# The scan's high weights loaded once a step, its gate and leak in one recurrence, and the output gate ahead of them

### What does this kernel compute?

```
x = x + gated_haar(x, cond)                 # becomes x * (2 + gate)
x = x + moe(x, cond)                        # a shared SwiGLU and 2 of 8 experts
# LSTM over 512 steps
A = x_t @ Wx + b + h @ Wh                   # i, f, o, g
c = sigmoid(f)*c + sigmoid(i)*tanh(g); h = sigmoid(o)*tanh(c); x = x + h
# leaky scan over 512 steps, z_t is x after the LSTM
gate = sigmoid(h @ Wh.T + z_t @ Wz.T + b)
h    = tanh(h * (1 - alpha) + gate * z_t);  x = x + h
```

### Which lines change?

`s_both` holds the two parts of the scan's state side by side. The matmuls with the low weights stay behind the LSTM's i, f and g; those with the high weights take both parts at once and come behind o. One filler piece moves ahead of o. VectorE adds the two sums (`s_sums`), ScalarE's tanh of them goes into `s_turn`, and one `tensor_tensor_scan` per step takes the place of two operations. It runs over pairs: the factors are 0 and tanh, the terms are z and z + leaked, so a pair gives z and then tanh * z + z + leaked, which is twice the state before its tanh. GpSimd makes z + leaked ahead of it. ScalarE's two tanh operations for the next state move to the start of the next step, between the two gelu operations.

```diff
+        s_add = sb("s_add", [P, 2, PART, KD, B, 2])
+        s_turn = sb("s_turn", [P, KD * B, 2])
+        s_links = sb("s_links", [P, KD * B, 2])
+        z_of = [s_add[:, r, :, :, :, 0].rearrange("p t k b -> p k t b") for r in range(2)]
+        s_pre = s_links[:, :, 1].rearrange("p (k b) -> p k b", b=B)
...
# GpSimd
+            def add_leaked(scan):
+                add = s_add[:, scan // PART % 2, scan % PART]
+                pool.wait_ge(z_ready, scan // PART + 1)
+                pool.wait_ge(leaked_ready, scan + 1)
+                pool.tensor_tensor(add[:, :, :, 1], add[:, :, :, 0], leaked[:, :, :], ALU.add).then_inc(add_ready, 1)
...
# ScalarE
+            def next_state(scan):
+                if not 0 <= scan < T:
+                    return
+                act.wait_ge(s_pre_done, scan + 1)
+                if scan < T - 1:
+                    act.activation(s_both[:, (scan + 1) % 2, :, 0, :], s_pre, ACT.Tanh, scale=0.5).then_inc(s_hi_ready, 1)
+                act.activation(s_hist[:, scan // PART % 2, :, scan % PART, :], s_pre, ACT.Tanh, scale=0.5)\
+                   .then_inc(s_hist_ready, 1)
+
             for s in range(BEGIN, END + 1):
+                scan = s - LAG
+                gelu(s, 0)
+                next_state(scan - 1)
                 split_high(s)
-                scan = s - LAG
+                gelu(s, 1)
...
-                if 0 <= scan < T:
-                    act.wait_ge(s_done, scan + 1)
-                    act.activation(s_gate[:, :, :],
-                                   scan_ps[:, :, scan % PART * B:(scan % PART + 1) * B], ACT.Tanh,
-                                   scale=0.5 / SCALE).then_inc(s_sig, 1)
...
                 if 0 <= scan < T:
-                    act.wait_ge(s_pre_done, scan + 1)
-                    if scan < T - 1:
-                        act.activation(s_hi[:, (scan + 1) % 2], s_pre[:, :, :], ACT.Tanh).then_inc(s_hi_ready, 1)
-                    act.activation(s_hist[:, scan // PART % 2, :, scan % PART, :], s_pre[:, :, :], ACT.Tanh)\
-                       .then_inc(s_hist_ready, 1)
+                    act.wait_ge(s_summed, scan + 1)
+                    act.activation(s_turn[:, :, 1], s_sums[:, :], ACT.Tanh, scale=0.5 / SCALE).then_inc(s_sig, 1)
...
# VectorE, behind the LSTM's cell
-                    dve.wait_ge(s_sig, scan + 1)
-                    dve.scalar_tensor_tensor(out=gated[:, :, :], in0=s_gate[:, :, :], scalar=1.0,
-                                             in1=z[:, scan // PART % 2, :, scan % PART, :], op0=ALU.add,
-                                             op1=ALU.mult).then_inc(s_gated, 1)
+                    s_at = scan % PART * B
+                    dve.wait_ge(s_done, scan + 1)
+                    dve.tensor_reduce(s_sums[:, :].rearrange("p (o b) -> p o b", b=B),
+                                      scan_ps[:, :, :, s_at:s_at + B].rearrange("p a o b -> p o b a"), AX.X, ALU.add)\
+                       .then_inc(s_summed, 1)
                 route_step(s)
-                if 0 <= scan < T:
-                    dve.wait_ge(s_gated, scan + 1)
-                    dve.wait_ge(leaked_ready, scan + 1)
-                    dve.scalar_tensor_tensor(out=s_pre[:, :, :], in0=gated[:, :, :], scalar=0.5,
-                                             in1=leaked[:, :, :], op0=ALU.mult, op1=ALU.add).then_inc(s_pre_done, 1)
...
# VectorE, behind h_both's high half and h2
-                    if s < T - 1:
-                        dve.wait_ge(h2_ready, s + 1)
-                        dve.tensor_tensor(h_both[:, (s + 1) % 2, :, 1, :], h_now, h_both[:, (s + 1) % 2, :, 0, :],
-                                          ALU.subtract).then_inc(lo_ready, 1)
+                if 0 <= scan < T:
+                    dve.wait_ge(s_sig, scan + 1)
+                    dve.wait_ge(add_ready, scan + 1)
+                    dve.tensor_tensor_scan(out=s_links[:, :, :].rearrange("p e n -> p (e n)"),
+                                           data0=s_turn[:, :, :].rearrange("p e n -> p (e n)"),
+                                           data1=s_add[:, scan // PART % 2, scan % PART].rearrange("p k b n -> p (k b n)"),
+                                           initial=0.0, op0=ALU.mult, op1=ALU.add).then_inc(s_pre_done, 1)
+                if 0 <= s < T - 1:
+                    dve.wait_ge(h2_ready, s + 1)
+                    dve.tensor_tensor(h_both[:, (s + 1) % 2, :, 1, :], h_now, h_both[:, (s + 1) % 2, :, 0, :],
+                                      ALU.subtract).then_inc(lo_ready, 1)
...
# TensorE, behind the LSTM's i, f and g
                     pe.wait_ge(s_hi_ready, scan + 1)
                     for o in range(KD):
                         for k in range(KD):
-                            for w in leak_p:
-                                add(scan_ps[:, o, s_at:s_at + B], w[:, k, P * o:P * (o + 1)], s_hi[:, scan % 2, k, :])
-                    pe.wait_ge(s_lo_ready, scan + 1)
-                    for o in range(KD):
-                        for k in range(KD):
-                            ins = add(scan_ps[:, o, s_at:s_at + B], leak_p[0][:, k, P * o:P * (o + 1)],
-                                      s_lo[:, scan % 2, k, :])
-                    ins.then_inc(s_done, 1)
+                            add(scan_ps[:, 0, o, s_at:s_at + B], leak_p[1][:, k, P * o:P * (o + 1)],
+                                s_both[:, scan % 2, k, 0, :])
+                pieces = fill_pieces(s)
                 if 0 <= s < T:
+                    fill(pieces[:1])
+                    pieces = pieces[1:]
                     pe.wait_ge(f_summed, s + 1)
                     for j in range(2, 4):
                         low_weights(fo_ps, j, FO_TILES[j])
                     for j in range(2, 4):
                         ins = high_weights(fo_ps, j, FO_TILES[j])
                     ins.then_inc(o_done, 1)
-                fill(s)
+                if 0 <= scan < T:
+                    pe.wait_ge(s_lo_ready, scan + 1)
+                    for o in range(KD):
+                        for k in range(KD):
+                            ins = add(scan_ps[:, :, o, s_at:s_at + B], leak_p[0][:, k, P * o:P * (o + 1)],
+                                      s_both[:, scan % 2, k])
+                    ins.then_inc(s_done, 1)
+                fill(pieces)
+                p = part_at(s, SCAN_INPUTS_AFTER)
+                if p is not None:
+                    scan_inputs(p)
```

More of the change, by code:

```diff
@@ L203, in build @@
         h2 = sb("h2", [P, 2, KD, PART, B])
-        z = sb("z", [P, 2, KD, PART, B])
-        s_gate = sb("s_gate", [P, KD, B])
-        gated = sb("gated", [P, KD, B])
+        s_add = sb("s_add", [P, 2, PART, KD, B, 2])
[3 more added lines that the diff above has]
+        s_pre = s_links[:, :, 1].rearrange("p (k b) -> p k b", b=B)
         leaked = sb("leaked", [P, KD, B])
-        s_pre = sb("s_pre", [P, KD, B])
-        s_hi = sb("s_hi", [P, 2, KD, B], F16)
-        s_lo = sb("s_lo", [P, 2, KD, B], F16)
+        s_both = sb("s_both", [P, 2, KD, 2, B], F16)
+        s_sums = sb("s_sums", [P, KD * B])
         s_hist = sb("s_hist", [P, 2, KD, PART, B])
@@ L220, in build @@
         tok_ps = pb("tok_ps", [P, 512])
-        scan_ps = pb("scan_ps", [P, KD, PTOK])
+        scan_ps = pb("scan_ps", [P, 2, KD, PTOK])
         w_cond, w_gate, w_vecs, w_bias = sem("w_cond"), sem("w_gate"), sem("w_vecs"), sem("w_bias")
@@ L252, in build @@
         z_ready, z_split, scan_in_done = sem("z_ready"), sem("z_split"), sem("scan_in_done")
-        s_done, s_sig, s_gated, s_pre_done = sem("s_done"), sem("s_sig"), sem("s_gated"), sem("s_pre_done")
-        s_hi_ready, s_lo_ready, leaked_ready = sem("s_hi_ready"), sem("s_lo_ready"), sem("leaked_ready")
+        s_done, s_summed, s_sig, s_pre_done = sem("s_done"), sem("s_summed"), sem("s_sig"), sem("s_pre_done")
+        s_hi_ready, s_lo_ready = sem("s_hi_ready"), sem("s_lo_ready")
+        leaked_ready, add_ready = sem("leaked_ready"), sem("add_ready")
         s_hist_ready = sem("s_hist_ready")
@@ L345, in _ @@
             pool.memset(cell_gates[:, 0, 3 * HB:4 * HB], 0.0).then_inc(consts, 1)
+            pool.memset(s_turn[:, :, :], 0.0).then_inc(consts, 1)
             pool.wait_ge(chain, CH_STATE)
@@ L351, in _ @@
                 .then_inc(lo_ready, 1)
-            pool.tensor_tensor(s_lo[:, 0], condT[:, :, :], s_hi[:, 0], ALU.subtract).then_inc(s_lo_ready, 1)
+            pool.tensor_tensor(s_both[:, 0, :, 1, :], condT[:, :, :], s_both[:, 0, :, 0, :], ALU.subtract).then_inc(s_lo_ready, 1)
             pool.tensor_tensor(leaked[:, :, :], condT[:, :, :], leak[:, :, :], ALU.mult).then_inc(leaked_ready, 1)
@@ L394, in _ @@
                     pool.wait_ge(z_ready, p + 1)
-                    pool.tensor_tensor(z_p[1][:, :, :], z[:, p % 2].rearrange("p k t b -> p k (t b)"),
-                                       z_p[0][:, :, :], ALU.subtract).then_inc(z_split, 1)
```

(65 more changed lines are left out.)

### What does the profiler show before the change?

How to read it: one execution, slowest core, us unless ns; L and a number is a source line. 1 busy time by engine, 2 the same in 40 slices (tenths; PEclk the granted TensorE clock), 3 DMA queues, 4 the chain that set the end, 5 groups by cost and what they waited for, 6 DMA issues and landing times.

```text
span 1271.2 us, 81517 instructions
## 1 busy us (share of the span) xinstructions
PE 1217.7 (96%) x33812; PEld 1166.4 (92%) x33812; DVE 1134.6 (89%) x6832; ACT 700.1 (55%) x3780; POOL 383.2 (30%) x1301
## 2 busy tenths in 40 slices
PE   4799999999999999999999999999999999999984
PEld 3689999999999999999999999999999999999873
DVE  5889999999999999999999999999999989999863
ACT  3545555555555555555555555555555555555543
POOL 3112333332333333233333323333332233332222
PEclk8999999999999999999999999999999999999855
DMA  9000000000000000000000000000000000000000
GB/s 301 6 7 11 8 13 10 13 12 12 11 9 13 11 13 12 12 11 9 13 10 13 13 11 13 9 12 10 13 13 11 13 9 11 7 9 9 6 7 8
DMA packets 34627, 22.62 MB, mean 18 GB/s; under 512 B 19280, under 2 KB 33232, under 8 KB 34256
## 3 DMA queue, kind: packets, MB, share of 16 engines
q1 hardware_dynamic: 33024, 17.31, 4.7%
q10 hardware_dynamic: 1232, 0.10, 0.1%
HBM read 13.20 MB, written 4.19 MB: 14 GB/s over the span
## 4 chain that ended last, share of the span: by engine, by line
PE 91%; DVE 5%; issue 1%; SPq 1%; ACT 1%; DMA 1%; POOLq 0%; POOL 0%; DVEq 0%
PE fo_ps L778 20%; PE up_ps L778 20%; PE ig_ps L778 20%; PE tok_ps L778 17%; PE scan_ps L778 14%; SPq L302 1%; DVE gate_sums L705 1%; DMA x_in<-x_dram 1%; PE tok_ps L859 0%; DVE gated L732 0%; DVE s_pre L739 0%; ACT cell_gates L467 0%; DVE parts L722 0%; DVE moe_sum L605 0%; DVE h_both L747 0%
## 5 line engine op out<-in xcount | busy, mean ns | idle before, releaser
L413 POOL TENSOR_TENSOR s_lo<-s_hist,s_hi 128x16 f16<-128x16 f32 x511 | 128.8, 252 | 790.8 <-ACT s_hist L484 788.8
L467 ACT ACTIVATE cell_gates<-gate_sums 128x48 f32<-128x48 f32 x512 | 124.6, 243 | 307.5 <-DVE gate_sums L705 307.4
L778 PE MATMUL fo_ps<-h_both,Wh_lo 128*128 128x8 f16 x4096 | 251.5, 167 | 14.7 <-DVE h_both L747 12.5
L778 PE MATMUL fo_ps<-h_both,Wh_hi 128*128 128x16 f16 x4096 | 250.5, 169 | 0.0
L705 DVE TENSOR_REDUCE gate_sums<-fo_ps 128x16 f32<-128x32 f32 x1024 | 190.2, 186 | 56.5 <-PE fo_ps L778 51.2
L778 PEld LDWEIGHTS fo_ps<-h_both,Wh_lo 128*128 128x128 f16 x4096 | 192.3, 96 | 43.4 <-DVE h_both L747 17.4
L778 PE MATMUL up_ps<-x_hi,W1e_hi 128*128 128x128 f16 x1024 | 194.5, 220 | 2.5 <-DVE hid_hi L619 2.0
L778 PE MATMUL up_ps<-x_lo,W1e_hi 128*128 128x128 f16 x1024 | 194.3, 220 | 0.0
L778 PE MATMUL up_ps<-x_hi,W1e_lo 128*128 128x128 f16 x1024 | 194.3, 220 | 0.0
L476 ACT ACTIVATE cell_gates<-gate_sums 128x16 f32<-128x16 f32 x512 | 110.8, 216 | 148.4 <-DVE gate_sums L705 148.4
L778 PE MATMUL ig_ps<-h_both,Wh_hi 128*128 128x16 f16 x4096 | 176.5, 169 | 0.0
(11 more groups left out here) (163 smaller groups left out, 4612.0 us busy)
## 6 DMA issues: line engine op xcount, KB each, us to landing
x_in<-x_dram SPq DMA_DIRECT2D x32, 128.0 KB, 2.5
out_dram<-y SPq DMA_DIRECT2D x64, 64.0 KB, 2.0
W1e_sb<-W1e_dram SPq DMA_DIRECT2D x4, 512.0 KB, 8.8
W2e_sb<-W2e_dram SPq DMA_DIRECT2D x4, 512.0 KB, 9.0
w_sb<-w_dram SPq DMA_DIRECT2D x3, 512.0 KB, 6.5
Wx_sb<-Wx_dram SPq DMA_DIRECT2D x1, 1024.0 KB, 8.9
Wh_sb<-Wh_dram SPq DMA_DIRECT2D x1, 1024.0 KB, 10.7
gateW<-L_W_dram SPq DMA_DIRECT2D x2, 256.0 KB, 3.3
```

Source lines behind the costliest of these rows:

```text
L413: pool.tensor_tensor(s_lo[:, (scan + 1) % 2], was, s_hi[:, (scan + 1) % 2], ALU.subtract)\
L467: act.activation(now[:, 0:3 * HB], gate_sums[:, s % 2, 0:3 * HB], ACT.Tanh, scale=0.5 / SCALE)\
L778: return mm(to, w, a, start=start, stop=True, skip_group_check=True)
```

### What were the times without the change?

| | before |
|---|---|
| median of 3 runs | 1275.47 us |
| profiled execution | 1273.0 us |
| its span | 1271.2 us |
| PE busy, matmuls | 1217.7 us (96%), 33812 |
| PEld busy | 1166.4 us (92%) |
| DVE busy | 1134.6 us (89%), 6832 instructions |
| ACT busy | 700.1 us (55%) |
| POOL busy | 383.2 us (30%) |
| mean granted clock | 0.966 of full speed |

### What did the forecast say?

TensorE was taken to bound the kernel wherever it has filler work. Saving 0.10 us a step over some 480 steps gives at most 48 us; two thirds, 32 us, were counted: 1244 us, range 1226 to 1264.

### What happened to the run time?

New time over old: 1.0335, so slower.

| | before | changed |
|---|---|---|
| median | 1275.18 us (4 runs) | 1317.28 us (4 runs, 1314.69 to 1319.65) |
| ratio of the two | | 1.0335 (95% interval 1.0316 to 1.0355) |
| profiled execution | 1273.0 us | 1319.3 us |
| its span | 1271.2 us | 1317.5 us |

A forecast was written before the change was run, and what follows sets the result against it.

The forecast's parts named there:

- the new costs lie mostly beside the path: In each step: the reduction, the recurrence and o's move were expected to add little to the path that sets the time.
- the reduction: On the scan's side of each step: it takes the place of the gate product; no time was given for it.
- The matmuls saved: TensorE's scan: eight matmuls a step instead of twelve, 0.10 us a step, at most 48 us over some 480 steps; 32 counted.
- The floor of the loop: The LSTM's own loop: 2.18 us without the signal to TensorE in a 2.30 us step; short steps would meet it.
- Long steps: Steps well above the LSTM loop's floor: they were to keep the whole gain of 0.10 us.
- The recurrence: VectorE, ahead of the low half's write: it was to fit a gap, 702.82 to 703.03 us, about one small operation.
- The way to a slower kernel: Recurrence outlasts VectorE's gap and waits for ScalarE; low half 0.15 us late, loop above 2.30 us: 1290 us; slower 0.12.
- The output gate o behind a filler piece: TensorE's order in a step: o was to stay roughly where it was, since eight scan matmuls left that place.

### Why was the prediction wrong?

- **The main cause of the loss** is a collision of GpSimd with VectorE that the prediction did not consider. The step that failed is its sentence that the new costs lie mostly beside the path: it named the reduction, the recurrence and o, and put GpSimd's new addition and its later start at nothing, without a reason. The change gives GpSimd an addition in each step and starts its work later, so that its wide operations begin 1.55 us and more behind the write of the LSTM's high state instead of 0.80 to 1.40 us. There they meet the product and the sum of the LSTM's cell, which read two operands from SBUF and stand until GpSimd's operation is nearly over: the product took 0.58 us in place of 0.19 us in one step. The two took 47.8 us more busy time over the kernel. With GpSimd's wide operations cut to 16 elements the changed kernel took 1266.32 us in place of 1317.28, and without the new addition 1268.84 us; with the same operations pushed late in the kernel before, by four more narrow operations on GpSimd and nothing else changed, that one went from 1273.36 to 1332.1 us. Cutting them in the kernel before gave nothing (1271.96 us).
- The Trainium skill, page "SBUF — State Buffer", section "Who interferes with whom", says that a VectorE instruction with two SBUF inputs contends with a GpSimd instruction that reads SBUF, and one with at most one SBUF input does not. The trace agrees in both halves: the cell product waited (0.58 us), and an operation of 0.41 us with an input in PSUM kept its 0.41 us under the same GpSimd instructions. The Trainium skill, section "Terms" of the same page "SBUF — State Buffer", says that the loser is blocked for the full instruction. The trace differs, and it decides: a cell product that started 0.16 us before the recorded end of GpSimd's operation took 0.21 us, so the release came before that end, and beside GpSimd's power operation of 1.65 us VectorE's operations with two SBUF inputs kept their 0.17 and 0.22 us.
- **The matmuls saved.** That four matmuls of 25 ns go in each step, 0.10 us, was right: 2048 fewer matmuls ran. The size of the gain was wrong: two thirds of an estimated 48 us, 32 us, were counted. The kernel before with eight scan matmuls and no other change took 1254.45 us, 19 us less than the 1273.40 us of the kernel before that ran beside it.
- **The floor of the loop** was read too low: 2.18 us without the signal to TensorE, against steps of 2.30 us. Undisturbed steps last 2.25 us from high state to high state in the changed kernel, and the shortest steps of the kernel before (2.24 to 2.26 us) already stood there. A step of 2.30 us can give 0.05 us, not 0.10. With the steps of before cut by 0.10 us down to that floor, 16 steps lose 0.84 of 37.16 us, an estimated 25 us over the kernel. Long steps were to keep the whole 0.10 us; with eight scan matmuls in the kernel before they gave 0.05 to 0.06 us.
- **What the rest of the change cost:** with GpSimd's wide operations narrow the changed kernel was 7.0 us faster than before (1273.36 to 1266.32), 12 us short of what the eight matmuls alone gave. Part of that is still the collision: GpSimd's operations of 16 elements lengthened the cell's product by some 0.06 us in 105 of 512 steps, 6.4 us in all. Another part is seen where TensorE also forms the scan's inputs, in two steps of 16: it waits there for the new sum of the scan's two halves, and one of the two lasted 2.38 us, where it had been 2.25 us. How much of the 12 us each makes was not tried.
- **The recurrence** was costed rightly: the low half of the LSTM's state starts 0.31 us behind the high half, where it had been 0.30 us, and TensorE waited for it in 3 steps of 512. The way to a slower kernel that the prediction named, this half coming 0.15 us late, had the right side and the wrong mechanism.
- **The output gate o behind a filler piece** did more than the prediction saw. In the kernel before with eight scan matmuls o waits for the sum of f, and lies 0.055 us behind the last scan matmul in most steps and 0.18 us in one of 16, where 0.025 us is the usual distance. With the piece ahead of o and the wide operations narrow, a step of 2.44 us fell by the whole 0.10 us. That the move did no harm elsewhere was not tried by itself.

### What carries over to other kernels?

An engine at 38% load can still set the time, by when it runs and not by how long. Before work is added to GpSimd or its inputs come later, list its long operations, ask where in the step they will then lie, and see whether an operation of VectorE on the critical loop with two SBUF inputs lies there; here the operations that read PSUM were the safe neighbours. And before TensorE's savings are counted, read the shortest steps of the old kernel: here they already stood at the floor to which the others could fall.

### What did the runs show of the hardware?

In the changed kernel GpSimd's longest operation held none of VectorE's up. The power of 128 x 8 elements took 1.65 us; VectorE's two-input operations, the recurrence among them, ran beside it at their usual length (timeline of the changed kernel, the first row is GpSimd's):

```profile
640.31 1.65 POOL L418 TENSOR_TENSOR exp_neg<-euler,neg_logits 128x8 f32<-128x8 f32 x1
...
640.48 0.17 DVE L754 SCALAR_TENSOR_TENSOR cell_gates<-parts 128x16 f32<-128x16 f32 x1
...
641.02 0.17 DVE L771 SCALAR_TENSOR_TENSOR h<-cell_gates,tanh_c 128x16 f32<-128x16 f32 x1
641.11 0.22 DVE L776 TENSOR_TENSOR_SCAN s_links<-s_turn,s_add 128x32 f32<-128x32 f32 x1
```

So it was not the time for which GpSimd was busy that blocked: its operations of 128 and 256 elements a partition lengthened the cell's product from 0.19 to between 0.45 and 0.58 us, those of 16 elements by about 0.06 us, and the power of 8 not at all. A recurrence over 32 elements took 0.22 us, 0.05 us more than a plain operation on 16.
